# Earlier loads of x tiles 4 to 7, and key mix and last key features ahead of the last half convolution

### What is the reference?

```python
xn = layernorm(x)                               # [4096, 1024] per core
q, k, v = split(xn @ Wqkv)                      # 8 heads of 128
tele = softmax over keys at offsets 0, 1, 2, 4, ... 2048   # sparse attention
conv = depthwise causal convolution of v, 7 taps
fq, fk = elu(q) + 1, elu(k) + 1                 # features of linear attention
low  = fq @ (fk.T @ v) / (fq @ fk.sum + 1e-6)
attn = xn + (tele + conv + low) @ Wo
xr, xk = mu * xn + (1 - mu) * xn_prev           # token mixes of the feed-forward part
ffn  = sigmoid(xr @ Wr) * (square(relu(xk @ Wk)) @ Wv)
return x + attn + ffn
```

### What was edited?

At the start, the loads of x tiles 4 to 7 no longer wait for the first half of the value weight, whose own load waits for x tile 0 and no longer for tile 1. The key weight's load no longer waits for the last of these tiles. The transposes of tiles 4 to 7 stand after value groups 4, 5 and 6 of stage 0, and no longer after group 7; ScalarE's sums move ahead, and VectorE's convolution of stage 0 comes after all four norms.

At the pass change VectorE makes the key mix of pass B (diff, mix_k, sum_k), then the last key features and the features of query tile 0, and then the last half convolution, with a scratch tile of its own (a_tmpz, on the key weight). So the second half of s_wv, which shares memory with the old scratch tile, is loaded earlier, and that half of the convolution is stored later. Buffers and waits of pass B follow, and ScalarE's last two squares of K move behind the first exponentials.

```diff
+    a_tmpz, _ = at("a_tmpz", [128, 2, 4, 4, 128], BF16, rk + 4096)
...
-    b_x, o = at("b_x", [128, 3, C], F32, r7)
-    b_t1, o = at("b_t1", [128, H, 128], BF16, o)
+    b_t1, o = at("b_t1", [128, H, 128], BF16, r7)
     b_t2, o = at("b_t2", [128, H, 128], BF16, o)
+    b_x, o = at("b_x", [128, 3, C], F32, o)
... load_tile
+        if r == 2:
+            e.wait_ge(SM["dv_conv"], 2 * NST)
... load_xx
-        if r < 3:
+        if r == 0:
+            e.wait_ge(SM["dv_conv"], 2 * NST)
+            e.wait_ge(SM["pe_t"], t_v(NST - 1, 3) + 1)
+        elif r < 3:
             e.wait_ge(SM["d_scva"], 16 * NST)
             e.wait_ge(SM["d_scvb"], 16 * NST)
-            e.wait_ge(SM["pe_t"], t_v(NST - 1, 3) + 1)
... sync_prog
-        e.wait_ge(SM["d_wv0"], 16)
         for r in range(4, 8):
             load_x(r)
... pool_prog
-        e.wait_ge(SM["d_x1"], 16)
+        e.wait_ge(SM["d_x0"], 16)
         e.dma_start(out=a_wpv[:, :, 0:512], ...)
         e.dma_start(out=a_wpv[:, :, 512:1024], ...)
         rstd(0)
         rstd(1)
         halo(0)
+        e.dma_start(out=a_wpk[:], ...)
         rstd(2)
-        e.wait_ge(SM["d_x2"], 32)
-        e.dma_start(out=a_wpk[:], ...)
         rstd(3)
...
-            if st > 1:
+            if 1 < st < NST - 1:
                 e.wait_ge(SM["d_scvb"], 16 * st)
                 keep_cv(e, st, 1)
+            if st == NST - 1:
+                e.wait_ge(SM["dv_fk"], NST)
+                e.dma_start(out=s_wv[:, 4:8, :], ...)
             keep_q(st)
 
-        e.wait_ge(SM["dv_fk"], NST)
-        e.dma_start(out=s_wv[:, 4:8, :], ...)
+        e.wait_ge(SM["d_scvb"], 16 * (NST - 1))
+        keep_cv(e, NST - 1, 1)
... tensor_prog
-            if st == 0 and g == 7:
-                for j in range(4):
+            if st == 0 and g in (4, 5, 6):
+                for j in {4: (0,), 5: (1,), 6: (2, 3)}[g]:
                     xn_tiles(1, j)
... scalar_prog
         for j in range(4):
             xn_out(0, j)
+        for r in (4, 5, 6):
+            sums(r)
...
-            if st == 0 and g in (3, 5, 6):
-                for r in {3: (4, 5), 5: (6,), 6: (7,)}[g]:
-                    sums(r)
-            if st == 0 and g == 7:
-                for j in range(4):
+            if st == 0 and g == 0:
+                sums(7)
+            if st == 0 and g in (4, 5, 6):
+                for j in {4: (0,), 5: (1,), 6: (2, 3)}[g]:
                     xn_out(1, j)
...
-            if b > 0:
+            if 0 < b < 7:
                 square(0, b - 1)
...
-            if g == 1:
-                square(0, 7)
+            if g in (0, 1):
+                square(0, 6 + g)
... conv
+            last = (st, q) == (NST - 1, 1)
+            tmp = a_tmpz if last else a_tmp
... vector_prog
-        conv(0, 0, 0, 1)
         row_sums(3)
         stats(3)
         norm(2)
         norm(3)
-        conv(0, 0, 1, 7)
+        conv(0, 0, 0, 7)
...
-                conv(st, 1, 0, 7)
-                fk(st)
-                fq_min(0)
-                fq_sum(0)
                 e.wait_ge(SM["d_c"], 48)
                 for q in range(4):
                     diff(0, q)
                 for h in range(H):
                     mix_k(0, h)
                 sum_k(0, 0)
                 sum_k(0, 1)
+                fk(st)
+                fq_min(0)
+                fq_sum(0)
+                e.wait_ge(SM["dv_fk"], NST)
+                conv(st, 1, 0, 7)
                 fq_min(1)
                 fq_sum(1)
... low_mul of tile 0
-                e.wait_ge(SM["d_scva"], 16 * NST)
-                e.wait_ge(SM["d_scvb"], 16 * NST)
+                e.wait_ge(SM["dv_conv"], 2 * NST)
+                e.wait_ge(SM["pe_t"], t_v(NST - 1, 3) + 1)
```

More of the change, by code:

```diff
@@ L449, in pool_prog @@
         halo(0)
+        e.dma_start(out=a_wpk[:], in_=wq3[:, :, 1024:2048]).then_inc(SM["d_wk"], 16)
         rstd(2)
-        e.wait_ge(SM["d_x2"], 32)
-        e.dma_start(out=a_wpk[:], in_=wq3[:, :, 1024:2048]).then_inc(SM["d_wk"], 16)
         rstd(3)
@@ L488, in pool_prog @@
             keep_k(st)
-            if st > 1:
+            if 1 < st < NST - 1:
                 e.wait_ge(SM["d_scvb"], 16 * st)
                 keep_cv(e, st, 1)
+            if st == NST - 1:
+                e.wait_ge(SM["dv_fk"], NST)
+                e.dma_start(out=s_wv[:, 4:8, :], in_=wvt_d.rearrange("(k p) m -> p k m", p=128)[:, 4:8, :]).then_inc(
+                    SM["d_wv2"], 16)
             keep_q(st)
-        e.wait_ge(SM["dv_fk"], NST)
-        e.dma_start(out=s_wv[:, 4:8, :], in_=wvt_d.rearrange("(k p) m -> p k m", p=128)[:, 4:8, :]).then_inc(SM["d_wv2"], 16)
+        e.wait_ge(SM["d_scvb"], 16 * (NST - 1))
+        keep_cv(e, NST - 1, 1)
         for g in range(NG):
@@ L934, in conv @@
                 after(cnt[0])
+                if last:
+                    e.wait_ge(SM["pe_a"], GROUP[NST - 1, 15])
                 tap(st, q, 0, acc)
-                made[0] = tap(st, q, 1, a_tmp[:, 1])
+                made[0] = tap(st, q, 1, tmp[:, 1])
                 j0 = 1
@@ L941, in conv @@
                 if j < 6:
-                    made[0] = tap(st, q, j + 1, a_tmp[:, (j + 1) % 2])
+                    made[0] = tap(st, q, j + 1, tmp[:, (j + 1) % 2])
                 after(n)
-                inst = e.tensor_tensor(acc, acc, a_tmp[:, j % 2], ALU.add)
+                inst = e.tensor_tensor(acc, acc, tmp[:, j % 2], ALU.add)
                 if j < 6:
@@ L961, in conv_done @@
         def conv_done(st):
-            return st + 2 if st < 2 else 2 * st + 2
+            return st + 2 if st < 2 else 2 * st + 2 if st < NST - 1 else 2 * st + 1
         def diff(st, q):
```

### What did one profiled run look like?

One profiled execution on the slowest core, in us unless ns is written; L12 is line 12 of the kernel. 1 busy time (PEld: TensorE's weight loads), 2 busy tenths in 40 slices (PEclk: granted clock), 3 DMA queues, 4 the chain that ended last, 5 costly groups with the idle time before them and its releaser, 6 DMA issues.

```text
span 1084.3 us, 24708 instructions; the slowest of 8 cores (1073.8 to 1084.3 us)
## 1 busy us (share of the span) xinstructions
PE 1030.7 (95%) x7696; PEld 588.9 (54%) x7696; DVE 822.1 (76%) x1785; ACT 664.4 (61%) x1092; POOL 81.3 (8%) x111
## 2 busy tenths in 40 slices
PE   3798999999999998999999999999999999999996
PEld 1344555545455554455555555556666666656663
DVE  4777685969696969488687787787787787787764
ACT  3456876777778657545646656547557557556550
POOL 1101111120211111000000000000000000000000
PEclk9899999999999999999999999999999999999998
DMA  9889797867764399824434444455455454444420
GB/s 178 156 191 202 119 208 207 156 191 164 183 178 108 117 168 234 241 89 147 128 103 164 164 144 140 147 174 170 145 194 164 150 169 177 163 157 176 137 108 40
DMA packets 76572, 172.17 MB, mean 159 GB/s; under 512 B 7712, under 2 KB 22048, under 8 KB 76448
## 3 DMA queue, kind: packets, MB, share of 16 engines
q1 hardware_dynamic: 53616, 101.32, 29.6%
q0 software_dynamic: 22832, 69.28, 28.3%
HBM read 126.46 MB, written 58.79 MB: 171 GB/s over the span
## 4 chain that ended last, share of the span: by engine, by line
PE 88%; DVE 4%; DMA 3%; issue 3%; ACT 1%; SPq 0%; DVEq 0%; POOLq 0%; ACTq 0%
PE PS L681 41%; PE PS L556 28%; PE PS L625 7%; PE PS L607 4%; PE PS L602 3%; DMA b_q<-q_sp 1%; PE PS L636 1%; PE PS L522 1%; PE PS L513 1%; PE PS L539 1%; DMA a_wpv<-wqkv 1%; PE PS L531 1%; PE PS L645 1%; DVE a_tmp L922 1%; DVE a_cv L944 1%
## 5 line engine op out<-in xcount | busy, mean ns | idle before, releaser
L844 ACT ACTIVATE b_e<-PS,s_con 128x512 bf16<-128x512 f32 (+1 forms) x368 | 220.1, 632 | 136.4 <-PE PS L607 129.1
L681 PE MATMUL PS<-b_wo,b_hf 128*128 128x512 bf16 x512 | 123.5, 385 | 1.2 <-DVE b_hf L1166 1.1
L681 PE MATMUL PS<-s_wv,b_ka 128*128 128x512 bf16 x512 | 120.7, 379 | 3.4 <-DVE b_r L1207 3.0
L681 PE MATMUL PS<-b_xk,s_wk 128*128 128x512 bf16 x512 | 119.9, 379 | 2.7 <-DVE b_xk L1004 2.5
L681 PE MATMUL PS<-s_wr,b_xr 128*128 128x512 bf16 x512 | 121.4, 381 | 0.8 <-ACT b_r L855 0.4
L556 PE MATMUL PS<-a_xf,a_wpv 128*128 128x512 bf16 x512 | 117.7, 386 | 3.8 <-DMA a_wpv<-wqkv 2.4
L556 PE MATMUL PS<-a_xf,a_wpk 128*128 128x512 bf16 x512 | 118.9, 386 | 2.2 <-issue 2.2
L944 DVE TENSOR_TENSOR a_cv<-a_cv,a_tmp 128x2048 bf16<-128x2048 bf16 x96 | 117.1, 1220 | 2.8 <-DVE a_cv L944 2.8
L556 PE MATMUL PS<-a_xf,a_wpq 128*128 128x512 bf16 x512 | 116.4, 379 | 0.0
L922 DVE TENSOR_SCALAR a_tmp<-a_vh,s_cw 128x512 bf16<-128x512 bf16 x384 | 109.5, 353 | 7.0 <-DVE a_cv L944 0.9
L625 PE MATMUL PS<-b_vn,b_e 128*128 128x129 bf16 x968 | 85.4, 221 | 1.5 <-DVE b_e L1116 0.7
(11 more groups left out here) (102 smaller groups left out, 1715.1 us busy)
## 6 DMA issues: line engine op xcount, KB each, us to landing
b_x<-x SPq DMA_DIRECT2D x32, 512.0 KB, 6.6
y<-b_x POOLq DMA_DIRECT2D x32, 512.0 KB, 3.1
b_vf<-v_sp SPq DMA_DIRECT2D x40, 258.0 KB, 5.6
a_x<-x SPq DMA_DIRECT2D x20, 512.0 KB, 8.9
b_kf<-k_sp SPq DMA_DIRECT2D x40, 256.0 KB, 4.9
v_sp<-a_vt POOLq DMA_DIRECT2D x8, 1032.0 KB, 7.1
b_vn<-v_sp SPq DMA_DIRECT2D x32, 258.0 KB, 4.5
b_X<-xn_sp SPq DMA_DIRECT2D x8, 1026.0 KB, 6.8
```

The lines of the kernel that those rows point to most:

```text
L681: last = e.matmul(bank(n % 3), lhs, rhs, start=(kc == 0), stop=(kc == 7), skip_group_check=True)
L844: e.activation(dst, src, AF.Exp, bias=s_con[:, 0:1], scale=SCL).then_inc(SM["ac_e"], 1)
```

### What were the times without the change?

| what | value |
|---|---|
| median of 3 runs | 1082.68 us (1081.31 to 1083.89) |
| the profiled execution: own time, span | 1085.9 us, 1084.3 us |
| TensorE, VectorE, ScalarE busy | 95%, 76%, 61% |
| one convolution tap (L922), x384 | 353 ns mean |
| one convolution add (L944), x96 | 1220 ns mean |
| load of an x tile in pass A (a_x<-x), x20 | 512 KB, median 8.9 us to landing |
| TensorE clock in the first slices of 27 us | 0.9, 0.8 of full speed |

### What was predicted before the run?

TensorE, busy for 95% of the span, was taken as the limit, so only its waits could be gained. The sum was 1082.7 - 3.4 - 0.4 - 1.7, about 1077.2 us, range 1073.5 to 1081.

### Faster or slower?

Change in run time: -0.30%.

The changed kernel takes 1078.87 us (median of 20 runs) against 1082.38 us of the kernel before (20 runs); the ratio is 0.9970, 95% interval 0.9956 to 0.9983, or some 3.2 us. Disturbed executions, up to 1232.5 us, are left out of every ratio and mean here. In the profiled execution the eight cores span 1067.5 to 1081.2 us, where they spanned 1073.8 to 1084.3 us before.

The account below looks back on a forecast made before the run.

Parts of the forecast that it names:

- two waits at the pass change: Pass change: TensorE's 0.88 us wait for key features and 2.51 us for the key mix both go, 3.4 us.
- later squares: Pass change: with ScalarE's squares of K later, the first exponential starts about 0.4 us sooner.
- the start: First value groups: second stage at 46 us instead of 47.34; gain 1.5 us, perhaps 4, entered as 1.7 in the sum.
- a margin of about 1 us: Pass change, VectorE: receptance mix after the moved convolution ends near 446 us; first mask wanted near 447 us.
- 3 were forecast: Start: earlier x tiles take bandwidth from the value weight, so the first value group comes some 3 us later.
- the transfers are saturated: Start: transfers look saturated, last x tile just before 36.15 us, and the same bytes must still come.
- the second half of the weight land near 35 us: Start: value weight's second half lands near 35 us; four groups and four transposes follow, about 11 us.
- the transposes inside the groups: Start: first value group to next stage nearer 18 us than 25.5: 15.7 us matmuls, about 4 us transposes, less slow-clock time.

### Why was the prediction right, and which terms were off?

The forecast was 1077.2 us, made of 3.4 us from two waits at the pass change, 0.4 us from later squares and 1.7 us from the start. The measured 1078.87 us lies in its range (1073.5 to 1081), on the side that was forecast; the gain was some 3.2 us where 5.5 were forecast.

**Main cause: two waits of TensorE at the pass change are gone.** TensorE waited 0.88 us for the last key features and 2.51 us for the key mix, both behind a half convolution on VectorE that was not yet needed. With the pass change alone the kernel takes 0.9967 of its time (0.9952 to 0.9982), some 3.6 us less, and the way from the last stage's first query group to the first dense K group falls from 19.3 to 15.6 us on every core. The forecast's 3.4 us was right to 0.3 us.

**The convolution did fit behind.** The forecast gave it a margin of about 1 us before the first mask. In the changed kernel's trace the receptance mix after it ends at 442.6 us and VectorE then waits 0.77 us for ScalarE before the first mask at 443.35 us: the margin is real and as small as it was said to be. In six profiled executions with the pass change (48 cores) TensorE never waits for a mask there.

**The clock after the wait was not in the forecast.** After the wait for the key mix (2.3 to 2.5 us) some cores went on at 1.2 GHz (granted 0.57 to 0.63 of full speed over the next 4 us): three cores of eight in the kernel before, five with the start alone, and from the first dense K group to the first R group these took 22.5 to 23.2 us where the others took 21.0 to 21.1. In the six executions with the pass change the granted clock was 1.00 in that window on all 48 cores. So on such a core the two waits were worth up to 2 us more than their own length.

**The later squares: 0.4 us forecast, nothing seen.** The forecast had the first exponential start sooner, since ScalarE's last two squares of K moved behind it. TensorE's wait for the first exponential does fall from 1.60 to 1.09 us, but the square put behind it delays the second one, which is now waited for 0.33 us (the first row is of the kernel before):

```profile
451.04 0.27 PE L602 MATMUL PS<-b_q,b_kn 128*128 128x128 bf16 x2 [1.60 <-ACT b_e L844]
...
443.50 0.27 PE L609 MATMUL PS<-b_q,b_kn 128*128 128x128 bf16 x2 [1.09 <-ACT b_e L852]
444.90 0.32 PE L609 MATMUL PS<-b_q,b_kn 128*128 128x128 bf16 x2 [0.33 <-ACT b_e L852]
```

From the first dense K group to the first R group a core at full clock took 21.0 to 21.1 us before, and 21.0 to 21.5 us with the change where it did not wait for the store of q. The squares were not tried alone.

**The start: 1.7 us forecast, 1.8 us measured.** The forecast's own times (47.34 us less 46) give 1.3 us, and its sum took 1.7. With the start alone the kernel takes 0.9983 of its time (0.9970 to 0.9995), and the first key group starts 2.1 us earlier as a mean over the cores. In the changed kernel the first value group starts 1.8 us later as a mean (3 were forecast). The reason given, that the transfers are saturated and that the same bytes must still come, holds in the main: the key weight's load was issued at 17.8 us instead of 36.2 us and landed at 53.4 us instead of 55.0. From 12 to 50 us the DMA engines of the slowest core before were busy for 0.93 of the time; they had one gap (0.19 from 33.5 to 36.5 us), since the key weight had not been issued, and the early issue fills it. The transfers at the start, before and then changed (the last figure is the median time to landing in us):

```profile
a_wpv<-wqkv POOLq DMA_DIRECT2D x2, 1024.0 KB, 15.6
a_wpk<-wqkv POOLq DMA_DIRECT2D x1, 2048.0 KB, 18.8
```

```profile
a_wpv<-wqkv POOLq DMA_DIRECT2D x2, 1024.0 KB, 24.5
a_wpk<-wqkv POOLq DMA_DIRECT2D x1, 2048.0 KB, 35.6
```

The Trainium skill says on the page "DMA: Bandwidth & Descriptors", section "Issuing engines are not separate DMA queues", that transfers issued by different engines end up on the same 16 DMA engines and interleave. The trace agrees: with the x tiles, issued by SyncE, and the key weight on the way beside them, the halves of the value weight, issued by GpSimd, took 24.5 us instead of 15.6.

The forecast had the second half of the weight land near 35 us (36.3 as a mean) and counted on the transposes inside the groups. These alone give nothing; the order of the loads is needed. With the transposes within the groups but the loads as before, the first key group started at 62.5 us, no sooner than with the old start on that chip (61.7 us); with the early loads it started there at 59.6 to 59.8 us. Something lands near 35 us in either order, and it is better that it be the weight, behind which TensorE goes on at once, than an x tile, behind which sums, normalisation and transposes stand: from the last landing to the first key group it was 24.6 to 25.4 us with the weight last and 27.4 to 28.1 us with an x tile last. Early loads without the moved transposes were not run, so whether the order alone would do is open.

**Why it was 3.2 us and not 5.5 us stays open in part.** The two parts alone multiply to 0.9950, and the changed kernel, timed again on another chip, came to 0.9957 (0.9938 to 0.9976), near the forecast. The time is that of the slowest of eight cores; averaged over the eight, that second timing gives 5.4 us (1075.0 to 1069.6 us), the whole forecast. In the execution profiled first, the transfers at the pass change took part of the gain back. The load of a weight had been put ahead of the last store of q; the store landed 21.4 us after its issue on the slowest core (9.6 us before), and on three cores of eight ScalarE waited 3.8 to 4.1 us for it. The slowest core then also ran its 16 matmuls of the first R groups in 5.84 us (4.48 before), at a granted clock of 0.50. Four cores lost another 0.5 to 1.9 us, since ScalarE waited for the load of the first query tile of pass B with query groups of pass A still to be copied out of TensorE's banks. And the slowest core of either profile was one on which TensorE had stood still for 4.08 us near 103 us, where nothing was changed. These waits are shown; that they are what separates the two timings is not, since the intervals of 0.9970 and 0.9957 overlap. Nor is the order of the store a remedy that the times show: with the store ahead of the load, on one chip, no core waited for it and the kernel was no faster (0.9963 beside 0.9957). There two cores of eight lost 2 and 6 us, where VectorE waited for the load of the next block of xn, but neither was the slowest, so why the time did not fall is not shown.

### What carries over to other kernels?

Look at what stands ahead of the work that the bottleneck engine waits for: here one half convolution, whose result was not needed yet, cost two waits of 3.4 us together, and moving it took 3.7 us off TensorE's path, where the earlier loads took some 2. Where transfers are saturated, an earlier issue brings the bytes hardly earlier (a load issued 18.4 us sooner landed 1.6 us sooner), but the order decides what lands last; let that be the operand with the shortest chain behind it. After removing a wait, see what the freed engine and the moved transfers now run into: here a store and two loads within 30 us. And where the time is that of the slowest core, look at what made that core the slowest before putting a shortfall down to the change.

### What was not expected of the hardware?

The same wait of 2.51 us was followed by full clock on some cores and by 1.2 GHz on others of the same execution: with the start alone 16 matmuls took 3.61 us on one core and 5.27 us on another. And the store of 1 MB of q, the same transfer behind the same weight load, landed in 10.6 to 21.7 us depending on the core and the chip.
